# Moving the second half of the output projection ahead of the leftover transposes on TensorE, in a fused cross-attention and tree-FFN kernel

## The chip, the cores and the metric

The kernel runs on one core of one Trainium2 chip. The metric is the device time of one execution in microseconds. It is given as the median of the runs, and the profile comes from one further execution of the same program. The five engines of the core (TensorE, VectorE, ScalarE, GpSimd and SyncE) each work through a list of instructions in the order in which it was written, and wait for each other through semaphores.

## What is computed

The input x is 2 sequences of 2048 rows of 512 numbers. First comes cross attention with 16 heads of 32 columns to a context of 77 rows per sequence, then a feed-forward part that is a binary tree of depth 8:

```python
def _L0_xattn_ref(x_q, x_k, x_v, W_Q, b_Q, W_K, b_K, W_V, b_V, W_O, b_O):
    Q = (x_q @ W_Q + b_Q).reshape(B, L, H, dk).transpose(0, 2, 1, 3)
    K = (x_k @ W_K + b_K).reshape(B, S, H, dk).transpose(0, 2, 1, 3)
    V = (x_v @ W_V + b_V).reshape(B, S, H, dk).transpose(0, 2, 1, 3)
    scores = jnp.einsum('bhld,bhsd->bhls', Q, K) / jnp.sqrt(jnp.float32(dk))
    attn = jax.nn.softmax(scores, axis=-1)
    ctx = jnp.einsum('bhls,bhsd->bhld', attn, V)
    return ctx.transpose(0, 2, 1, 3).reshape(B, L, H * dk) @ W_O + b_O
...
x = x + _L0_xattn_ref(_layernorm(x), ctx_1024, ctx_1024, ...)
x = x + _L0_ffn_ref(_layernorm(x), ...)   # gates, leaf probabilities, leaf values, Wout
```

## The kernel before

The 4096 rows of x stay on the chip as 32 tiles of 128 rows. Part A does the attention tile by tile, part B the feed-forward part in 16 pairs of tiles. The change is in part A alone.

Float32 accuracy is made from float16 products: each operand is split into a high and a low half and multiplied in three passes (`PASSES`), so one product of a chunk is three matmuls. The high half is made by ScalarE (a copy to float16) and the low half by VectorE or GpSimd (the value less its high half).

A tile has 16 heads in four groups g = 0 to 3 of four heads. Part A is software-pipelined, and every engine has its own `body(i, ...)`, which is called for i = -2 to 33. The two batches are two loops of two tiles per turn, for i = 2 to 15 and 18 to 29; i = 16, 17 and 30 on are written out. I call the call with number i body i, and in the loops the even bodies are the first of their turn and the odd ones the second. In body i TensorE runs, in the order of the code:

- g = 0: `scores(i, 0)` (L381, 3 matmuls of 308 columns); `probs_T(i-1, 3)` (L394, 3 float32 transposes of the last group's probabilities of the tile before); `pv(i-1, 2)` (L406, 9 small matmuls, probabilities times values); `project(i-2, [2, 3])` (L455, 6 matmuls of 512 columns, the second half of the output projection of the tile before that); `x_T(i+1)` (L419, 8 transposes of the next tile's normalised x).
- g = 1: `scores(i, 1)`, `probs_T(i, 0)`, `pv(i-1, 3)`, then `q_chunks(i+1, [0, 1])` (L430, 24 matmuls, the first half of the query projection of the next tile).
- g = 2: scores, `probs_T(i, 1)`, `pv(i, 0)`, then `q_chunks` [2], `ctx_T` half 0 (L443), `q_chunks` [3], `ctx_T` half 1.
- g = 3: scores, `probs_T(i, 2)`, `pv(i, 1)`, `project(i-1, [0, 1])` (L455, the first half of that projection).

Around the start of a body the other engines do this, each strictly in its written order:

- VectorE, g = 0: `row_max(i, 0)` (L766), `inverse_sums` (L789), `less_max(i, 0)` (L774), `probs_low(i-1, 3)` (L780, waits for ScalarE's high half), `context(i-1, 0)` (L795, the normalised context of heads 0 to 7), `residual(i-2)` (L814, waits for the projection's end). At g = 3 it does `q_bias(i+1)` (L802), which waits for the last query matmul of L430, and the normalisation of x for tile i+2.
- ScalarE: `probs_high(i-1, 3)` (L1034, waits for `probs_T`), `exp(i, 0)` (L1028), `ctx_high(i-1, 0)` (L1040, waits for `context`), and then `x_T_out(i+1)` (L1022), which takes the transposed x out of PSUM. `q_chunks(i+1, [0, 1])` waits for that copy and for `residual(i-2)`, since projection and queries share one PSUM bank (`qw_bank`).
- GpSimd: the low half of the next tile's x (L1205), for which `x_T` waits.

Body 31 (i = NT-1) has no further x to transpose or project; `leaf_values` (L545) stands there instead and waits for the residual of tile 29. Body 32 is written apart.

Of the kernel before, what the change touches and what calls it, by code (L numbers as in the profile page):

```python
# [51 lines left out]
def build(nc, x, ctxT, W_Q, b_Q, W_K, b_K, W_V, b_V, W_O, b_O, Wq, routersT, leafvT, WoutT, Wout_b,  # L52
          eye, eye16, ones_cols, out):
    ctx = ExitStack()
    with ctx:
# [123 lines left out]
        def wait(eng, s, v):  # L179

            if not isinstance(v, int) or v > 0:
                eng.wait_ge(s, v)
# [16 lines left out]
        def s_bank(n2):  # L199
            return bank[:, n2, 0:GS]  # L200
# [7 lines left out]
        def max_room(n):  # L208

            return (bank[:, 7, 0:256], bank[:, 5, 0:256], bank[:, 3, 0:256], bank[:, 1, GS:GS + 160],  # L210
                    bank[:, 0, GS:GS + 160], bank[:, 7, 0:256])[n]
# [23 lines left out]
        def has(i, *offs):  # L235

            return not isinstance(i, int) or all(0 <= i + o < NT for o in offs)
# [88 lines left out]
        def _(pe):  # L326
# [9 lines left out]
            def max_rows(n, c, at):  # L336

                if n == 0:
                    pe.wait_ge(consts_set, 32)
                    pe.wait_ge(ones_set, 1)  # L340
                pe.wait_ge(absmax_done, n + 1)
                nc.tensor.transpose(at[0:1, 0:P], am[:, c:c + 1], ident[:]).then_inc(maxT_mm, 1)

            def max_to_all(n, c, at):

                pe.wait_ge(max1_done, n + 1)
                nc.tensor.matmul(at[:, P:P + 1], ones_r[0:1, :], mx1[0:1, c:c + 1], start=True, stop=True).then_inc(maxB_mm, 1)
# [12 lines left out]
            def gates(ms):  # L360

                pe.wait_ge(fq_in, 16)
                pe.wait_ge(rt_in, 16)
                for m in ms:
                    for k in range(KC):
                        mm = nc.tensor.matmul(bank[:, 4 + m // 2, (m % 2) * 256:(m % 2) * 256 + NI],
                                              fq_f[:, k, m * P:(m + 1) * P], rt_f[:, k, :], start=(k == 0), stop=(k == KC - 1))
                if ms[-1] == KC - 1:
                    mm.then_inc(g_mm, 1)

            def scores(i, g, par, b):
                n = 4 * i + g
                if g % 2 == 0:
                    wait(pe, ql_done, 2 * i + g // 2 + 1)
                wait(pe, sub_done, n - 1)
                if isinstance(i, int) and (i, g) in ((0, 1), (TPB, 0)):
                    max_rows(3 + i // TPB, (WO_, G_)[i // TPB], max_room(3 + i // TPB))
                if isinstance(i, int) and (i, g) in ((0, 3), (TPB, 2)):
                    max_to_all(3 + i // TPB, (WO_, G_)[i // TPB], max_room(3 + i // TPB))
                for a, w in PASSES:  # L380
                    mm = nc.tensor.matmul(s_bank(n2(g)), qT[:, par, a, g, :], kd[:, b, w, g, :],  # L381
                                          start=(a == w == 0), stop=(w == 1))
                mm.then_inc(s_mm, 1)

            def n2(g):
                return g % 2

            def probs_T(i, g):
                n = 4 * i + g
                wait(pe, exp_done, n + 1)  # L390
                wait(pe, pTh_done, n - 1)
                wait(pe, pTl_done, n - 1)
                for c in range(RC):
                    mm = nc.tensor.transpose(pT_bank(n2(g))[:, c * P:(c + 1) * P], pr[:, n2(g), c * CR:(c + 1) * CR], ident[:])  # L394
                mm.then_inc(pT_mm, 1)
# [51 lines left out]
            def project(i, ks):  # L447
                if ks[0] == 0:
                    wait(pe, cxT_ready, i + 1)

                    wait(pe, qf_done, min(i + 3, NT) if isinstance(i, int) else i + 3)
                for k in ks:
                    for a, w in PASSES:
                        at = (a * KC + k) * P
                        mm = nc.tensor.matmul(qw_bank, cxT[:, at:at + P], wo_s[:, w, k, :],  # L455
                                              start=(k == a == w == 0), stop=(k == KC - 1 and w == 1))
                if ks[-1] == KC - 1:
                    mm.then_inc(wo_mm, 1)

            def body(i, par, b, b_before):  # L460
                if isinstance(i, int) and i == 0:
                    pe.wait_ge(kf_done, 1)
                    max_rows(2, V_, max_room(2))
                    gates([0])
                    max_to_all(2, V_, max_room(2))
                if isinstance(i, int) and i == NT:

                    b_x_T(0)
                    project(i - 2, [2, 3])
                    probs_T(i - 1, 3)  # L470
                    pv(i - 1, 2, b_before)
                    b_logits(0, 0, [0])
                    pv(i - 1, 3, b_before)
                    b_logits(0, 0, [1])
                    pe.wait_ge(cx_done, 2 * NT)
                    leaf_values(1, [0, 1])
                    ctx_T(i - 1, 0)
                    ctx_T(i - 1, 1)
                    project(i - 1, [0, 1, 2, 3])
                    b_x_T(1)  # L480
                    leaf_values(1, [2, 3])
                    return
                if isinstance(i, int) and i > NT:
                    return
                for g in range(NG):
                    if has(i, 0):
                        if isinstance(i, int) and i == TPB and g == 0:
                            pe.wait_ge(vd_in[1], 16 * VD_MOVES)
                        if isinstance(i, int) and i in (0, TPB) and g == 0:
                            pe.wait_ge(lo_set[K_], HG * (b + 1))  # L490
                        if isinstance(i, int) and i == 0 and g == 0:
                            pe.wait_ge(kf_done, 1)
                            pe.wait_ge(vf_done, 1)
                        scores(i, g, par, b)
                    if g == 0 and has(i, -1):
                        probs_T(i - 1, 3)
                    if g > 0 and has(i, 0):
                        probs_T(i, g - 1)
                    if g < 2 and has(i, -1):
                        pv(i - 1, g + 2, b_before)  # L500
                    if g >= 2 and has(i, 0):
                        if isinstance(i, int) and i == 0 and g == 2:
                            pe.wait_ge(vd_ones, 1)
                            pe.wait_ge(vd_in[0], 16 * VD_MOVES)
                            pe.wait_ge(gf_done, 1)
                        pv(i, g - 2, b)
                    if g < 2 and isinstance(i, int) and i == 0:
                        gates([[1, 2], [3]][g])
                    if g == 0:
                        if has(i, -2):  # L510
                            project(i - 2, [2, 3])
                        if has(i, 1):
                            x_T(i + 1, 1 - par)
                    if g == 1 and has(i, 1):
                        if isinstance(i, int) and i == -1:
                            pe.wait_ge(lo_set[WQ_], KC)
                        q_chunks(i + 1, [0, 1])
                    if g == 2:
                        if has(i, 1):
                            q_chunks(i + 1, [2])  # L520
                        if has(i, -1):
                            ctx_T(i - 1, 0)
                        if has(i, 1):
                            q_chunks(i + 1, [3])
                        if has(i, -1):
                            ctx_T(i - 1, 1)
                    if g in (1, 2) and isinstance(i, int) and i == NT - 1:
                        if g == 1:
                            pe.wait_ge(x2_done, NT - 2)
                        leaf_values(0, range(2 * g - 2, 2 * g))  # L530
                    if g == 3 and isinstance(i, int) and i == NT - 1:
                        pe.wait_ge(lv_copied, 1)
                    if g == 3 and has(i, -1):
                        if isinstance(i, int) and i == 1:
                            pe.wait_ge(lo_set[WO_], 2)
                        project(i - 1, [0, 1])
                        if isinstance(i, int) and i == 1:
                            pe.wait_ge(lo_set[WO_], KC)
# [773 lines left out]
```

## Time and profile before

| | us |
|---|---|
| median of 3 runs | 567.38 (566.78 to 569.23) |
| profiled execution | 567.18 |
| its span | 565.2 |
| TensorE busy | 496.4 (88%) |
| VectorE busy | 479.0 (85%) |
| ScalarE busy | 337.6 (60%) |
| GpSimd busy | 300.5 (53%) |

The span is the time from the first to the last instruction that the profile shows; some 2 us of the time lie around it. The timeline shows instructions with their start and length in us from the span's start. Equal instructions that follow each other are merged into one row; a bracket tells how long the engine sat idle before the row and who released it.

### The profile page before, as it was taken

Reading aid. Unit: us, or ns where it says so; the run is one execution under the profiler, and the core shown is the slowest. Engines: PE = TensorE matmul, PEld = TensorE weight load, DVE = VectorE, ACT = ScalarE, POOL = GpSimd, SP = SyncE. Lnnn points to the kernel's source line nnn. Section 1 sums busy time; section 2 is a strip of 40 time slices with the busy share of each in tenths; the row PEclk is TensorE's granted clock in tenths of the full one; section 3 lists DMA queues with packets and bytes.
Section 4 is the critical chain, followed back from the end, with each engine's and each line's share of the span. In section 5 each row is a group of like instructions: output and inputs, shape, how many; then the busy total and the mean of one; then the engine's idle time right before and its main releaser. Section 6 shows DMA issues by size and latency. Waiting matters only on the chain.

```text
span 565.2 us, 15849 instructions
## 1 busy us (share of the span) xinstructions
PE 496.4 (88%) x5426; PEld 372.8 (66%) x5426; DVE 479.0 (85%) x1033; ACT 337.6 (60%) x610; POOL 300.5 (53%) x405
## 2 busy tenths in 40 slices
PE   4669699999999999999999999999968778667796
PEld 4257577877877887777787788786645455544562
DVE  2476798989989889999998998999488999999985
ACT  1235566656656666666665666666666766566662
POOL 5214566455455555555545555555676757566550
PEclk9789699999999999999999999999997898997999
DMA  8904920000000000000000000000000101011013
GB/s 286 347 3 95 415 73 2 0 0 0 0 0 0 0 0 0 2 2 2 0 0 0 0 0 0 0 0 2 2 1 1 75 39 75 37 66 45 37 74 150
DMA packets 16244, 25.90 MB, mean 46 GB/s; under 512 B 6283, under 2 KB 9995, under 8 KB 15320
## 3 DMA queue, kind: packets, MB, share of 16 engines
q1 hardware_dynamic: 15928, 25.53, 12.5%
q8 instruction: 17, 0.28, 0.2%
q14 instruction: 11, 0.09, 0.0%
q10 hardware_dynamic: 288, 0.00, 0.0%
HBM read 16.83 MB, written 8.39 MB: 45 GB/s over the span
## 4 chain that ended last, share of the span: by engine, by line
PE 49%; DVE 30%; issue 11%; ACT 5%; DMA 2%; DVEq 1%; SPq 1%; POOL 1%; ACTq 0%; POOLq 0%
PE bank L430 15%; DVE wv_f L953 11%; PE bank L455 7%; PE bank L394 6%; PE bank L406 5%; PE bank L381 5%; DVE cT L802 4%; DVE df L774 3%; ACT pr L1028 3%; DVE st L919 2%; PE bank L419 2%; DVE wk_f L935 2%; PE bank L604 2%; DMA ident<-in_eye 2%; PE bank L576 2%
## 5 line engine op out<-in xcount | busy, mean ns | idle before, releaser
L1028 ACT ACTIVATE pr<-df,dq 128x308 f32<-128x308 f32 x128 | 70.7, 553 | 74.2 <-DVE df L774 74.1
L430 PE MATMUL bank<-xT,wq_s 128*128 128x128 f16 x1536 | 102.3, 220 | 1.8 <-ACT xT L1022 1.7
L455 PE MATMUL bank<-wo_s,v_room 128*128 128x512 f16 x384 | 93.2, 379 | 1.2 <-ACT v_room L1045 1.1
L430 PEld LDWEIGHTS bank<-xT,wq_s 128*128 128x128 f16 x1536 | 89.3, 98 | 2.4 <-ACT xT L1022 1.3
L953 DVE TENSOR_TENSOR wv_f<-wv_f 128x8 f32<-128x8 f32 (+6 forms) x112 | 81.7, 729 | 3.9
L1214 POOL TENSOR_TENSOR cxh<-cx,cxh 128x256 f16<-128x256 f32 x64 | 43.2, 675 | 65.7 <-ACT cxh L1040 65.6
L381 PE MATMUL bank<-kd,qT 128*128 128x308 f16 x384 | 72.4, 298 | 4.5 <-DVE kd L694 3.9
L1034 ACT ACTIVATE pT<-bank 103x384 f16<-103x384 f32 x128 | 62.8, 491 | 21.6 <-PE bank L394 15.5
L394 PE MATMUL bank<-ident,pr 128*103 128x128 f32 x384 | 65.4, 280 | 10.9 <-ACT pr L1028 10.7
L604 PE MATMUL bank<-lv_s,v_room 128*128 128x512 f16 x192 | 51.3, 424 | 24.9 <-DVE wk_f L935 23.2
L780 DVE TENSOR_TENSOR pT<-bank,pT 103x384 f16<-103x384 f32 x128 | 69.4, 542 | 4.3 <-ACT pT L1034 4.1
L1201 POOL TENSOR_TENSOR qT<-cT,qT 128x256 f16<-128x256 f32 x64 | 43.4, 679 | 47.5 <-DVE qT L809 47.5
L394 PEld LDWEIGHTS bank<-ident,pr 128*103 128x103 f32 x384 | 51.4, 170 | 24.2 <-ACT pr L1028 12.6
L766 DVE TENSOR_REDUCE mx<-bank 128x4 f32<-128x308 f32 x128 | 60.0, 469 | 6.4 <-PE bank L381 6.1
L774 DVE TENSOR_TENSOR df<-bank,mx 128x308 f32<-128x308 f32 x128 | 59.5, 465 | 3.7
L406 PE MATMUL bank<-vd,pT 103*128 103x66 f16 x1152 | 56.4, 194 | 0.0
L406 PEld LDWEIGHTS bank<-vd,pT 103*128 103x128 f16 x1152 | 50.5, 98 | 6.4 <-issue 5.2
L1205 POOL TENSOR_TENSOR xnh<-xn,xnh 128x512 f16<-128x512 f32 x32 | 37.7, 1177 | 31.4 <-ACT xnh L1017 31.4
L455 PEld LDWEIGHTS bank<-wo_s,v_room 128*128 128x128 f16 x384 | 33.1, 97 | 32.2 <-ACT v_room L1045 1.2
L604 PEld LDWEIGHTS bank<-lv_s,v_room 128*128 128x128 f16 x192 | 19.3, 106 | 50.9 <-DVE wk_f L935 19.6
L576 PE MATMUL bank<-g_s,xT 128*128 128x255 f16 x384 | 47.9, 284 | 4.4 <-ACT xT L1116 4.4
L381 PEld LDWEIGHTS bank<-kd,qT 128*128 128x128 f16 x384 | 33.7, 99 | 18.0 <-DVE kd L694 4.0
(106 smaller groups left out, 881.7 us busy)
## 6 DMA issues: line engine op xcount, KB each, us to landing
out_x<-wk_f SPq DMA_DIRECT2D x15, 512.0 KB, 2.6
xs<-in_x SPq DMA_DIRECT2D x7, 1024.0 KB, 10.9
wk_f<-in_W_K SPq DMA_DIRECT2D x4, 256.0 KB, 4.7
wq_f<-in_W_Q SPq DMA_DIRECT2D x1, 1024.0 KB, 7.9
wv_f<-in_W_V SPq DMA_DIRECT2D x1, 1024.0 KB, 9.5
xs<-in_x SPq DMA_DIRECT2D x2, 512.0 KB, 10.4
wo_f<-in_W_O SPq DMA_DIRECT2D x1, 1024.0 KB, 12.4
fq_f<-in_Wq SPq DMA_DIRECT2D x1, 1024.0 KB, 12.1
```

What stands on the lines that cost most here:

```text
L381: mm = nc.tensor.matmul(s_bank(n2(g)), qT[:, par, a, g, :], kd[:, b, w, g, :], start=(a == w == 0), stop=(w == 1))
L394: mm = nc.tensor.transpose(pT_bank(n2(g))[:, c * P:(c + 1) * P], pr[:, n2(g), c * CR:(c + 1) * CR], ident[:])
L406: mm = nc.tensor.matmul(o_bank(g // 2)[:, at:at + 2 * VW], pT[0:CR, n2(g), a, c * P:(c + 1) * P], vd[0:CR, c, b, w, g, :, :], start=(g % 2 ...
L430: mm = nc.tensor.matmul(qw_bank[:, m * P:(m + 1) * P], wq_s[:, w, k, m * P:(m + 1) * P], xT[:, 0, at:at + P], start=(n == k == 0), stop=(n ...
L455: mm = nc.tensor.matmul(qw_bank, cxT[:, at:at + P], wo_s[:, w, k, :], start=(k == a == w == 0), stop=(k == KC - 1 and w == 1))
L604: mm = nc.tensor.matmul(bank[:, at_bank + t, :], lT[:, at:at + P], lv_s[:, w, c, :], start=(c == a == w == 0), stop=(c == LC - 1 and w == 1))
L766: nc.vector.tensor_reduce(mx[:, g % 2, :], s_of(g), AX_X, ALU.max).then_inc(max_done, 1)
L774: nc.vector.tensor_tensor(df[:, g % 2, :].rearrange("p (h s) -> p h s", h=HG), s_of(g), mx[:, g % 2, :].unsqueeze(2).to_broadcast([P, HG, ...
L780: nc.vector.tensor_tensor(pT[0:CR, g % 2, 1, :], pT_bank(g % 2), pT[0:CR, g % 2, 0, :], ALU.subtract).then_inc(pTl_done, 1)
L953: nc.vector.tensor_tensor(dst[:, :, 0:2 * n].rearrange("p t (n s) -> p t n s", s=2), src[:, :, 0:n].unsqueeze(3).to_broadcast([P, 2, n, 2] ...
L1028: nc.scalar.activation(pr[:, g % 2, 0:GS], df[:, g % 2, :], ACT.Exp, scale=dq[:, DQ_EXP:DQ_EXP + 1]).then_inc(exp_done, 1)
L1034: nc.scalar.activation(pT[0:CR, g % 2, 0, :], pT_bank(g % 2), ACT.Copy).then_inc(pTh_done, 1)
```

## The change

In TensorE's `body`, `project(i - 2, [2, 3])` moves from behind `pv(i - 1, 2)` to right behind `scores(i, 0)`, ahead of `probs_T(i - 1, 3)`. It is the same for every i from 2 to 31. No instruction is added or removed, no wait is changed, and the lists of the other engines stay as they are.

```diff
@@ -492,6 +492,8 @@
                             pe.wait_ge(kf_done, 1)
                             pe.wait_ge(vf_done, 1)
                         scores(i, g, par, b)
+                    if g == 0 and has(i, -2):
+                        project(i - 2, [2, 3])
                     if g == 0 and has(i, -1):
                         probs_T(i - 1, 3)
                     if g > 0 and has(i, 0):
@@ -507,8 +509,6 @@
                     if g < 2 and isinstance(i, int) and i == 0:
                         gates([[1, 2], [3]][g])
                     if g == 0:
-                        if has(i, -2):
-                            project(i - 2, [2, 3])
                         if has(i, 1):
                             x_T(i + 1, 1 - par)
                     if g == 1 and has(i, 1):
```

TensorE at the start of an odd body in the loop, before (`qT` and `kd` are queries and keys, `wo_s` the output weights, `pr` the probabilities, `pT` their transpose, `xnh` the normalised x):

```order
L381 MATMUL bank<-kd,qT 128x308 [waits sub_done]
L381 MATMUL bank<-kd,qT 128x308 x2
L182 REGISTER_ALU
L394 MATMUL bank<-ident,pr 103x128 [waits pTl_done,pTh_done,exp_done]
L394 MATMUL bank<-ident,pr 103x128 x2
L406 MATMUL bank<-vd,pT 128x66 [waits cx_done,pTl_done,pTh_done]
L406 MATMUL bank<-vd,pT 128x66 x8
L455 MATMUL bank<-wo_s,v_room 128x512 x6
L182 REGISTER_ALU
L419 MATMUL bank<-ident,xnh 128x128 [waits cxT_ready,xnl_done,xnh_done]
L419 MATMUL bank<-ident,xnh 128x128 x7
```

and now:

```order
L381 MATMUL bank<-kd,qT 128x308 [waits sub_done]
L381 MATMUL bank<-kd,qT 128x308 x2
L455 MATMUL bank<-wo_s,v_room 128x512 x6
L182 REGISTER_ALU
L394 MATMUL bank<-ident,pr 103x128 [waits pTl_done,pTh_done,exp_done]
L394 MATMUL bank<-ident,pr 103x128 x2
L406 MATMUL bank<-vd,pT 128x66 [waits cx_done,pTl_done,pTh_done]
L406 MATMUL bank<-vd,pT 128x66 x8
L182 REGISTER_ALU
L419 MATMUL bank<-ident,xnh 128x128 [waits cxT_ready,xnl_done,xnh_done]
L419 MATMUL bank<-ident,xnh 128x128 x7
```

The six matmuls L455 stand two steps earlier; L394 and L406, the transposes and the product of the groups left over, stand behind them, and L419 has L406 instead of L455 ahead of it.

ScalarE at the same place, the same before and now: `pT` written is the high half of the leftover group's probabilities, `pr` the exponentials of the new tile, `cxh` the high half of the context, `xT` the transposed x.

```order
L1034 ACTIVATE pT<-bank 103x384 [waits pv_mm,pT_mm]
L182 ISA
L182 REGISTER_ALU [waits sub_done]
L1028 ACTIVATE pr<-df,dq 128x308 [waits pT_mm]
L182 ISA
L1040 ACTIVATE cxh<-cx 128x256 [waits cxT_mm,cx_done]
L1022 ACTIVATE xT<-bank 128x512 [waits q_mm,xT_mm]
L1034 ACTIVATE pT<-bank 103x384 [waits pv_mm,pT_mm]
```

VectorE at the same place, also unchanged (`cx` is the context, `xs` the tile with the residual added):

```order
L766 TENSOR_REDUCE mx<-bank 128x4 [waits s_mm]
L182 ISA
L789 RECIPROCAL rden<-bank 128x8 [waits pv_mm]
L182 REGISTER_ALU [waits max_done]
L774 TENSOR_TENSOR df<-bank,mx 128x308 [waits exp_done]
L780 TENSOR_TENSOR pT<-bank,pT 103x384 [waits pTh_done]
L182 REGISTER_ALU
L182 REGISTER_ALU [waits rden_done]
L795 TENSOR_TENSOR cx<-bank,rden 128x256 [waits cxl_done]
L814 ISA [waits xb_done,wo_mm]
L814 SCALAR_TENSOR_TENSOR xs<-bank,dq,xs 128x512
```

Nothing moves on these two engines. What moved is the instruction that L1034 waits for through `pT_mm`: it now comes behind six matmuls of 512 columns.

## Rows read from the trace of the kernel before

**Rows 1.** The page's first part: busy us, share of span, instructions.
```profile
PE 496.4 (88%) x5426; PEld 372.8 (66%) x5426; DVE 479.0 (85%) x1033; ACT 337.6 (60%) x610; POOL 300.5 (53%) x405
```

**Rows 2.** Timeline, `q_bias` of bodies 1 and 30: start, us, engine, line, operation, tiles.
```profile
70.27 0.69 DVE L802 TENSOR_TENSOR cT<-bank,bq_c 128x512 f32<-128x512 f32 x1 [0.65 <-PE bank L430]
...
384.07 0.66 DVE L802 TENSOR_TENSOR cT<-bank,bq_c 128x512 f32<-128x512 f32 x1
```

**Rows 3.** Timeline of an odd body in the loop, from `q_bias` to `q_bias`.
```profile
254.66 0.69 DVE L802 TENSOR_TENSOR cT<-bank,bq_c 128x512 f32<-128x512 f32 x1 [0.67 <-PE bank L430]
...
256.87 0.56 PE L381 MATMUL bank<-kd,qT 128*128 128x308 f16 x3
...
257.61 0.57 PE L394 MATMUL bank<-ident,pr 128*103 128x128 f32 x3 [0.18 <-ACT pr L1028]
...
258.35 1.16 POOL L1205 TENSOR_TENSOR xnh<-xn,xnh 128x512 f16<-128x512 f32 x1 [1.02 <-ACT xnh L1017]
...
258.45 1.46 PE L455 MATMUL bank<-wo_s,v_room 128*128 128x512 f16 x6
...
259.75 0.61 PE L419 MATMUL bank<-ident,xnh 128*128 128x128 f16 x8
...
259.89 0.42 ACT L1040 ACTIVATE cxh<-cx 128x256 f16<-128x256 f32 x1 [0.16 <-DVE cx L795]
...
260.19 0.56 PE L381 MATMUL bank<-kd,qT 128*128 128x308 f16 x3
...
260.39 0.60 ACT L1022 ACTIVATE xT<-bank 128x512 f32<-128x512 f32 x1
...
260.58 0.49 PE L394 MATMUL bank<-ident,pr 128*103 128x128 f32 x3
...
261.19 1.51 PE L430 MATMUL bank<-xT,wq_s 128*128 128x128 f16 x24
...
265.38 0.69 DVE L802 TENSOR_TENSOR cT<-bank,bq_c 128x512 f32<-128x512 f32 x1 [0.53 <-PE bank L430]
```

**Rows 4.** Timeline of body 32, where a projection stands ahead of leftover transposes.
```profile
398.62 1.46 PE L455 MATMUL bank<-wo_s,v_room 128*128 128x512 f16 x6
...
399.91 0.49 PE L394 MATMUL bank<-ident,pr 128*103 128x128 f32 x3
...
400.44 0.49 ACT L1034 ACTIVATE pT<-bank 103x384 f16<-103x384 f32 x1 [0.60 <-PE bank L394]
...
401.89 0.42 ACT L1040 ACTIVATE cxh<-cx 128x256 f16<-128x256 f32 x1 [0.95 <-DVE cx L795]
```

**Rows 5.** Timeline of body 18, from `ctx_high` to the query matmuls.
```profile
249.48 0.42 ACT L1040 ACTIVATE cxh<-cx 128x256 f16<-128x256 f32 x1 [0.16 <-DVE cx L795]
...
249.81 0.58 ACT L1022 ACTIVATE xT<-bank 128x512 f32<-128x512 f32 x1
...
250.44 1.51 PE L430 MATMUL bank<-xT,wq_s 128*128 128x128 f16 x24
```

**Rows 6.** Timeline of an even body in the loop, the one after rows 3.
```profile
267.60 0.56 PE L381 MATMUL bank<-kd,qT 128*128 128x308 f16 x3
...
268.51 0.55 PE L394 MATMUL bank<-ident,pr 128*103 128x128 f32 x3 [0.35 <-ACT pr L1028]
...
269.17 0.49 ACT L1034 ACTIVATE pT<-bank 103x384 f16<-103x384 f32 x1 [0.17 <-PE bank L394]
...
272.06 1.51 PE L430 MATMUL bank<-xT,wq_s 128*128 128x128 f16 x24
...
276.26 0.69 DVE L802 TENSOR_TENSOR cT<-bank,bq_c 128x512 f32<-128x512 f32 x1 [0.54 <-PE bank L430]
```

**Rows 7.** Timeline of body 31, without `x_T` and `q_chunks`.
```profile
386.44 0.57 PE L381 MATMUL bank<-kd,qT 128*128 128x308 f16 x3
...
388.86 0.42 ACT L1040 ACTIVATE cxh<-cx 128x256 f16<-128x256 f32 x1 [0.24 <-DVE cx L795]
...
389.00 0.75 DVE L814 SCALAR_TENSOR_TENSOR xs<-bank,dq,xs 128x512 f32<-128x512 f32 x1 [0.17 <-PE bank L455]
```

## The prediction

> **What bounds the kernel now.** I read the page's first part first: TensorE is busy for 88% of the span and no other engine for more [rows 1]. That share mixes two parts, so I took the chain of waits next, which in part A runs mostly along TensorE, and then the timeline of single tiles. The clock that matters is `q_bias`, once a tile: VectorE stands idle for half a microsecond ahead of it and is released by TensorE's last query matmul [rows 3, 6], so the other engines start each tile anew from TensorE. From body 1 to body 30 it runs from 70.27 to 384.07, which is 313.8 us for 29 tiles or 10.82 us a tile [rows 2]. Two kinds alternate: 265.38 - 254.66 = 10.72 us where the odd body starts within, and 276.26 - 265.38 = 10.88 us where the even one does [rows 3, 6].
>
> Within a tile TensorE waits at one place. Scores, transposes and PV of g = 1 need 261.19 - 260.19 = 1.00 us from start to start, the same work of g = 0 needs 258.45 - 256.87 = 1.58 us [rows 3]: the transposes wait for the exponentials of the tile before, and PV for its low half. That is 0.58 us in odd bodies, some 0.74 in even ones (0.16 us longer), on average 0.66. This is what stands to be filled.
>
> **What the change does.** It removes and adds no instruction. It moves the six projection matmuls, which take 259.75 - 258.45 = 1.30 us [rows 3] and wait for nothing new, into that gap. They are longer than the gap. The transposes L394 then start at scores + 0.39 + 1.30 us (0.39 us for three score matmuls: 260.58 - 260.19). In the odd body of rows 3 that is 256.87 + 1.69 = 258.56, not 257.61: 0.95 us later.
>
> Who waits for them: ScalarE's `probs_high` (L1034), and in ScalarE's list behind it `exp`, `ctx_high` (L1040) and `x_T_out` (L1022); on VectorE `probs_low` (L780), and behind it `context`, for which `ctx_high` waits. Without `x_T_out` no query matmul L430 can start, and L430 leads to the next `q_bias`. So the leftover transposes have a path of their own to the bound of the tile, and the question is its slack.
>
> Its length can be read where the kernel already has this order. In body 32 a half projection starts at 398.62, the transposes behind it at 399.91, `probs_high` at 400.44, and `ctx_high` at 401.89: 3.27 us from the projection's first matmul to `ctx_high` [rows 4]. From `ctx_high` to `x_T_out` it is 0.33 us and from there to L430 0.63 us where TensorE's own x transposes are long done [rows 5]. (The 0.50 us of rows 3 between L1040 and L1022 is no price of ScalarE: L419 ends at 259.75 + 0.61 = 260.36, and L1022 starts 0.03 us behind.) From the scores of g = 0 to L430 the new path is 0.39 + 3.27 + 0.33 + 0.63 = 4.62 us.
>
> Before, L430 started 261.19 - 256.87 = 4.32 us after the scores in the odd body [rows 3] and 272.06 - 267.60 = 4.46 us in the even one [rows 6]. In even bodies ScalarE takes up the transposes later: 268.51 + 0.55 = 269.06, and L1034 starts at 269.17, 0.11 us behind, against 0.04 us in rows 4 (399.91 + 0.49 to 400.44). That adds 0.07, so the new path is 4.69 us there. L430 starts later by 4.62 - 4.32 = **0.30 us** in odd and by 4.69 - 4.46 = **0.23 us** in even bodies. Everything from L430 to the next scores is TensorE's own row of matmuls or starts from it, so the delay recurs in every tile.
>
> What else moves I cost at nothing, with this cover. `residual` finds its projection done (six matmuls that end 1.2 us earlier) and comes right behind `context`; in the odd body of rows 3 it would end at about 260.49 - 0.08 + 0.75 = 261.2 us (`context` ends 0.04 us before `ctx_high` at 260.53, the residual overlaps it by some 0.08 us and takes 0.75 us as in rows 7), before L430 at 261.49. VectorE takes up its delay in the 0.53 us idle ahead of `q_bias` [rows 3]. `x_T` would be reached at 256.87 + 1.00 + 1.30 = 259.17, but GpSimd's low half ends only at 258.35 + 1.16 = 259.51 [rows 3], so it starts near 259.63, 0.12 us earlier than before; that gain vanishes, as L430 waits for ScalarE anyway. If the idle ahead of `q_bias` were used up, another 0.1 us a tile would be lost.
>
> ScalarE and VectorE run strictly in order in this trace: in rows 3 no L1022 stands ahead of its L1040, though nothing in L1022's own waits asks for that. By the Trainium skill ("TensorE: Matmul & The Clock Gate", the table at its head) both have a strict first-in-first-out queue of 8, while TensorE's may pull weight loads ahead; the rows agree, and the sum is the same by both.
>
> The sum: 29 tiles at the mean of 0.30 and 0.23, 0.265 us, are 7.7 us. Body 31 has its own price, since it has less slack there: `ctx_high` stands 388.86 - 386.44 = 2.42 us behind the scores [rows 7], and would stand 0.39 + 3.27 = 3.66 us behind them, 1.24 us more; the residual waits 0.17 us for TensorE now and no longer then, so VectorE's next groups start some 1.1 us later, and the row of waits to the end of part A hangs on them. 7.7 + 1.1 = 8.8 us, so the profiled execution goes from 567.18 to 576.0 us, and the median, 0.2 us higher, from 567.38 to about **576 us**. Bodies 2, 16 and 17 aren't regular and I count them like the rest; a few tenths each way.
>
> The bounds of the one uncertain price: the least for `ctx_high` to `x_T_out` is rows 5's 0.33 us, the most the 0.50 us of rows 3. With 0.50 each tile loses 0.17 us more, 4.9 us, and the time is 581 us. I take 0.33, as the row of rows 3 has another releaser.
>
> **The rivals.**
>
> *The gap is filled and TensorE gains.* For it: TensorE has the largest share [rows 1], and the gap is real. If nothing but TensorE's row counted, 29 x 0.66 = 19.1 us would go, and the time would be 548 us. The Trainium skill's "Perfetto Trace Analysis" (Optimization Strategy) says to look for the gaps of the most-contended engine and to make what blocks it start sooner or end faster; read as filling the gap, it gives this rival. Even then GpSimd's low half holds `x_T` as worked out: 0.12 us gained in odd, 0.28 in even bodies, 0.20 x 29 = 5.8 us, so 561.5 us. It decides if the new path to L430 is shorter than 4.32 - 0.12 = 4.20 us, 0.4 us less than rows 4 and 5 add up to. Against it stands that their rows are of the same instructions. This is the rival on the other side.
>
> *No change.* The path comes out at 4.3 to 4.5 us, in the slack of today: L430 starts as before, TensorE's 0.66 us of waiting is only moved to behind `x_T`, and body 31 alone costs its 1.1 us: 568.5 us.
>
> *A greater loss.* `x_T_out` comes 0.50 us behind `ctx_high`, or VectorE's delay outlasts its idle time ahead of `q_bias`: 0.43 us a tile, 12.5 us, and body 31: 581 us.
>
> *The change doesn't do what it says.* The rows of the order show the six matmuls moved; I give this no chance of its own.
>
> **How the numbers follow.** Forecast (0.2 to 0.35 us a tile lost, 572 to 579 us): 0.66. Greater loss (580 to 584): 0.16. No change (567 to 570): 0.09. Gain (548 to 564): 0.09. A measurement of this kernel can tell about 0.5%, 2.8 us, from no change. The predicted time is the forecast's, 576 us. The range reaches up to 582, over the greater loss, and down to 570, over half of what lies between forecast and no change, and leaves out the gain and the ends of the others. Faster by over 0.5%: 0.08; within 0.5%: 0.08; slower by over 0.5%: 0.84.
>
> **What would show it.** In the new trace there would be a period of `q_bias` near 11.02 us (odd) and 11.11 us (even); L394 starting 0.95 us later behind the scores, with no wait of its own; L1040 3.66 us behind the scores; L1022 0.33 us behind L1040 and a wait of L430 for ScalarE's L1022 of about 0.4 us in each tile (TensorE would get there at 259.63 + 0.44 + 1.00 = 261.07), where there was none; VectorE waiting over half a microsecond for L1034 ahead of L780; L814 without a wait. If L430 doesn't wait for L1022, or the period is under 10.8 us, the forecast is wrong at the path's length; if L1022 stands over 0.4 us behind L1040, its second piece is mis-sized. If the periods are right and the total isn't, the irregular bodies are what I mis-sized.

## The result, and the profile after

The changed kernel runs in 579.63 us in the median of 4 runs (579.04 to 579.82), the kernel before beside it in 568.31 us. The ratio is 1.0189, with a 95% interval of 1.0141 to 1.0238: slower by 1.9%. The profiled execution has a span of 577.7 us, 12.5 us more than before.

The page of the changed kernel, first part and three groups of its fifth part (busy us, mean ns, then the idle time of the engine ahead of them and its releaser):

```profile
PE 494.5 (86%) x5426; PEld 379.0 (66%) x5426; DVE 479.4 (83%) x1033; ACT 329.2 (57%) x610; POOL 302.1 (52%) x405
...
L430 PE MATMUL bank<-xT,wq_s 128*128 128x128 f16 x1536 | 103.1, 221 | 11.4 <-ACT xT L1022 11.3
...
L1034 ACT ACTIVATE pT<-bank 103x384 f16<-103x384 f32 x128 | 62.5, 489 | 48.3 <-PE bank L394 44.5
...
L780 DVE TENSOR_TENSOR pT<-bank,pT 103x384 f16<-103x384 f32 x128 | 69.7, 544 | 23.3 <-ACT pT L1034 23.3
```

The same two groups before:

```profile
L430 PE MATMUL bank<-xT,wq_s 128*128 128x128 f16 x1536 | 102.3, 220 | 1.8 <-ACT xT L1022 1.7
...
L780 DVE TENSOR_TENSOR pT<-bank,pT 103x384 f16<-103x384 f32 x128 | 69.4, 542 | 4.3 <-ACT pT L1034 4.1
```

TensorE's busy time is nearly what it was [rows 1]. L430 waits 11.3 us for ScalarE's L1022, where it was 1.7, and VectorE's L780 waits 23.3 us for L1034, where it was 4.1. The idle time counts from the modelled end of a matmul, so the wait of L430 is understated there.

The clock of the tile, `q_bias` of bodies 1 and 30, against [rows 2]:

```profile
72.10 0.69 DVE L802 TENSOR_TENSOR cT<-bank,bq_c 128x512 f32<-128x512 f32 x1 [1.56 <-PE bank L430]
...
394.34 0.69 DVE L802 TENSOR_TENSOR cT<-bank,bq_c 128x512 f32<-128x512 f32 x1
```

That is 322.24 us for 29 tiles instead of 313.80. The odd body that answers to [rows 3]:

```profile
261.52 0.69 DVE L802 TENSOR_TENSOR cT<-bank,bq_c 128x512 f32<-128x512 f32 x1 [0.67 <-PE bank L430]
...
263.73 0.56 PE L381 MATMUL bank<-kd,qT 128*128 128x308 f16 x3
...
264.12 1.46 PE L455 MATMUL bank<-wo_s,v_room 128*128 128x512 f16 x6
...
265.22 1.16 POOL L1205 TENSOR_TENSOR xnh<-xn,xnh 128x512 f16<-128x512 f32 x1 [1.02 <-ACT xnh L1017]
...
265.42 0.49 PE L394 MATMUL bank<-ident,pr 128*103 128x128 f32 x3
...
265.94 0.49 ACT L1034 ACTIVATE pT<-bank 103x384 f16<-103x384 f32 x1 [0.80 <-PE bank L394]
...
266.47 0.56 DVE L780 TENSOR_TENSOR pT<-bank,pT 103x384 f16<-103x384 f32 x1 [0.54 <-ACT pT L1034]
...
266.48 0.61 PE L419 MATMUL bank<-ident,xnh 128*128 128x128 f16 x8 [0.29 <-issue]
...
267.27 0.74 DVE L814 SCALAR_TENSOR_TENSOR xs<-bank,dq,xs 128x512 f32 x1
...
267.39 0.42 ACT L1040 ACTIVATE cxh<-cx 128x256 f16<-128x256 f32 x1 [0.52 <-DVE cx L795]
...
267.64 0.44 PE L406 MATMUL bank<-vd,pT 103*128 103x66 f16 x9
...
267.71 0.58 ACT L1022 ACTIVATE xT<-bank 128x512 f32<-128x512 f32 x1
...
268.35 1.51 PE L430 MATMUL bank<-xT,wq_s 128*128 128x128 f16 x24 [0.27 <-ACT xT L1022]
...
272.55 0.69 DVE L802 TENSOR_TENSOR cT<-bank,bq_c 128x512 f32<-128x512 f32 x1 [0.65 <-PE bank L430]
```

The projection (264.12) follows the scores without a gap and the transposes (265.42) follow it: the old wait is gone. But from there the chain runs down without slack: L1034, L780, `context`, L1040 at 267.39, L1022 at 267.71, L430 at 268.35, which is 4.62 us behind the scores instead of 4.32. TensorE started the PV of g = 1 (L406) at 267.64 and would have been at L430 at 267.92, since L430 came 0.28 us behind that PV before the change; it waits 0.43 us. `x_T` (266.48) stood idle for 0.29 us; the bracket names no releaser, but GpSimd's low half (L1205), for which it waits, ends at 265.22 + 1.16 = 266.38. The period is 272.55 - 261.52 = 11.03 us. The even body behind it, against [rows 6]:

```profile
274.77 0.56 PE L381 MATMUL bank<-kd,qT 128*128 128x308 f16 x3
...
276.46 0.49 PE L394 MATMUL bank<-ident,pr 128*103 128x128 f32 x3
...
277.07 0.49 ACT L1034 ACTIVATE pT<-bank 103x384 f16<-103x384 f32 x1 [0.90 <-PE bank L394]
...
279.47 1.51 PE L430 MATMUL bank<-xT,wq_s 128*128 128x128 f16 x24 [0.36 <-ACT xT L1022]
...
283.68 0.69 DVE L802 TENSOR_TENSOR cT<-bank,bq_c 128x512 f32<-128x512 f32 x1 [0.66 <-PE bank L430]
```

L430 stands 4.70 us behind the scores, and the period is 11.13 us. ScalarE's L1034 starts 0.12 us behind the end of the transposes here (276.46 + 0.49 = 276.95), 0.03 us in the odd body. Body 31, against [rows 7], and the half projection of body 32, against [rows 4]:

```profile
396.68 0.57 PE L381 MATMUL bank<-kd,qT 128*128 128x308 f16 x3
...
400.23 0.74 DVE L814 SCALAR_TENSOR_TENSOR xs<-bank,dq,xs 128x512 f32<-128x512 f32 x1
...
400.35 0.42 ACT L1040 ACTIVATE cxh<-cx 128x256 f16<-128x256 f32 x1 [0.52 <-DVE cx L795]
...
410.10 1.46 PE L455 MATMUL bank<-wo_s,v_room 128*128 128x512 f16 x6
```

`ctx_high` stands 3.67 us behind the scores instead of 2.42, and from `q_bias` of body 30 to that projection it is 15.76 us instead of 398.62 - 384.07 = 14.55.

So 8.44 us of the span come from the 29 tiles and 1.21 us from body 31, 9.65 us together. The other 2.8 us lie where the change moved nothing. `q_bias` of body 1 comes at 72.10 instead of 70.27, 1.83 us later before the first moved instruction runs. Some 1.0 us lies behind the half projection of body 32: 167.6 us to the end of the span instead of 166.6. In the twelve kernels of this study that last stretch took 166.2 to 168.8 us, longest in n5 (168.8) and shortest in e10 (166.2), which has all six matmuls ahead, so it doesn't follow the change. In the stretch of the value projection the granted clock differed. The windows of 20 to 31 us, before and after (busy us of TensorE, its weight loads, VectorE, ScalarE, GpSimd; then the clock as a share of 2.4 GHz, DMA share, GB/s):

```profile
20.00:31.00 11.00, 10.22 (x41) 4.38 (x42) 6.20 (x12) 4.18 (x8) 3.12 (x9) 0.84 0.71 265
```

```profile
20.00:31.00 11.00, 11.00 (x26) 4.10 (x26) 4.68 (x12) 2.85 (x5) 3.13 (x9) 0.70 0.72 270
```

Body 1 differed too. From 53 to 70 us the granted clock was 0.70 before and 0.63 after, and the first twelve query matmuls of its g = 2 (L430) took 0.83 us before and 1.44 us after. Six of the twelve kernels have the same instructions on all engines up to there: the two, n5, n4, e2 and e4. In them `q_bias` of body 1 came between 69.64 and 72.10 us, the earlier the higher the clock from 20 to 31 us (0.87 for the first, 0.70 for the last). That window doesn't decide alone: e1 and e5, alike up to there, had 0.86 and 0.74 and came at 69.55 and 69.18. What sets the clock of a start is not settled, nor is how much of this spread would appear between executions of one kernel, as each was profiled once. The comparisons below therefore rest on the periods of regular bodies, nearly all of which repeat within some 0.02 us, and on the sum of the 29 tiles. That sum holds the period of body 2, which came out between 11.0 and 11.7 us.

### The profile page after: what moved, and what is told of

Read it like the earlier page. It is cut to its first block, busy times and chain, and to the rows that moved or that the text cites. A ratio compares the mean times of both kernels' runs of the same rounds, so it can differ in the third digit from the quotient of the medians.

```text
span 577.7 us, 15849 instructions
## 1 busy us (share of the span) xinstructions
PE 494.5 (86%) x5426; PEld 379.0 (66%) x5426; DVE 479.4 (83%) x1033; ACT 329.2 (57%) x610; POOL 302.1 (52%) x405
## 4 chain that ended last, share of the span: by engine, by line
PE 53%; DVE 24%; issue 9%; ACT 8%; DMA 2%; DVEq 1%; SPq 1%; POOL 1%; ACTq 0%; POOLq 0%
PE bank L430 16%; PE bank L455 14%; DVE wv_f L953 12%; PE bank L381 7%; PE bank L394 5%; ACT xT L1022 3%; PE bank L406 3%; ACT pT L1034 3%; DVE wk_f L935 2%; DVE cx L795 2%; PE bank L443 2%; DVE st L919 2%; DMA ident<-in_eye 2%; PE bank L356 2%; PE bank L604 1%
## 5 line engine op out<-in xcount | busy, mean ns | idle before, releaser
L430 PE MATMUL bank<-xT,wq_s 128*128 128x128 f16 x1536 | 103.1, 221 | 11.4 <-ACT xT L1022 11.3
L430 PEld LDWEIGHTS bank<-xT,wq_s 128*128 128x128 f16 x1536 | 89.4, 99 | 15.4 <-ACT xT L1022 14.4
L455 PE MATMUL bank<-wo_s,v_room 128*128 128x512 f16 x384 | 93.2, 379 | 1.1 <-ACT v_room L1045 1.1
L1034 ACT ACTIVATE pT<-bank 103x384 f16<-103x384 f32 x128 | 62.5, 489 | 48.3 <-PE bank L394 44.5
L780 DVE TENSOR_TENSOR pT<-bank,pT 103x384 f16<-103x384 f32 x128 | 69.7, 544 | 23.3 <-ACT pT L1034 23.3
L953 DVE TENSOR_TENSOR wv_f<-wv_f 128x8 f32<-128x8 f32 (+6 forms) x112 | 84.1, 751 | 3.9
L394 PE MATMUL bank<-ident,pr 128*103 128x128 f32 x384 | 63.9, 276 | 4.0 <-ACT pr L1028 4.0
L774 DVE TENSOR_TENSOR df<-bank,mx 128x308 f32<-128x308 f32 x128 | 60.8, 475 | 3.7
L394 PEld LDWEIGHTS bank<-ident,pr 128*103 128x103 f32 x384 | 54.0, 171 | 13.8 <-ACT pr L1028 5.5
L455 PEld LDWEIGHTS bank<-wo_s,v_room 128*128 128x128 f16 x384 | 35.2, 98 | 33.8 <-ACT v_room L1045 1.2
L406 PE MATMUL bank<-vd,pT 103*128 103x66 f16 x1152 | 56.6, 194 | 0.0
L1205 POOL TENSOR_TENSOR xnh<-xn,xnh 128x512 f16<-128x512 f32 x32 | 37.7, 1178 | 32.2 <-ACT xnh L1017 32.2
L406 PEld LDWEIGHTS bank<-vd,pT 103*128 103x128 f16 x1152 | 53.0, 98 | 1.8 <-issue 0.2
L576 PE MATMUL bank<-g_s,xT 128*128 128x255 f16 x384 | 46.1, 278 | 4.0 <-ACT xT L1116 4.0
```

Source lines behind the costliest of these rows:

```text
L406: mm = nc.tensor.matmul(o_bank(g // 2)[:, at:at + 2 * VW], pT[0:CR, n2(g), a, c * P:(c + 1) * P], vd[0:CR, c, b, w, g, :, :], start=(g % 2 ...
L430: mm = nc.tensor.matmul(qw_bank[:, m * P:(m + 1) * P], wq_s[:, w, k, m * P:(m + 1) * P], xT[:, 0, at:at + P], start=(n == k == 0), stop=(n ...
L774: nc.vector.tensor_tensor(df[:, g % 2, :].rearrange("p (h s) -> p h s", h=HG), s_of(g), mx[:, g % 2, :].unsqueeze(2).to_broadcast([P, HG, ...
L780: nc.vector.tensor_tensor(pT[0:CR, g % 2, 1, :], pT_bank(g % 2), pT[0:CR, g % 2, 0, :], ALU.subtract).then_inc(pTl_done, 1)
L953: nc.vector.tensor_tensor(dst[:, :, 0:2 * n].rearrange("p t (n s) -> p t n s", s=2), src[:, :, 0:n].unsqueeze(3).to_broadcast([P, 2, n, 2] ...
L1034: nc.scalar.activation(pT[0:CR, g % 2, 0, :], pT_bank(g % 2), ACT.Copy).then_inc(pTh_done, 1)
```

## The experiments

Theory: the loss is the path from the late transposes L394 over L1034, L780, `context`, L1040 and L1022 to L430. Rivals: VectorE's later groups, or TensorE itself being slower in the new order. (Odd and even are the periods of regular bodies, the fourth column is `q_bias` of body 1 to body 30, in us.)

| kernel | odd | even | 29 tiles | median |
|---|---|---|---|---|
| before | 10.72 | 10.88 | 313.80 | 568.3 |
| the change: six matmuls ahead | 11.03 | 11.13 | 322.24 | 579.63 |
| e1: and `x_T_out` first | 10.83 | 10.93 | 316.67 | 571.82 |
| e1b: `x_T_out` first, old order | 10.72 | 10.88 | 314.14 | 568.21 (one run) |
| e5: e1 and `residual` first | 10.58 | 10.59 | 308.13 | 561.24 |
| n5: five ahead | 10.82 | 10.92 | 316.81 | 573.95 (one run) |
| n4: four ahead | 10.60 | 10.70 | 310.84 | 567.35 (one run) |
| e2: three ahead | 10.58 | 10.59 | 308.62 | 563.07 |
| e4: the change, body 31 as before | 11.03 | 11.13 | 322.69 | 577.04 (one run) |
| e3: e2 and `x_T` behind `scores(i, 1)` | 10.45 | 10.57 | 307.02 | 561.74 |
| e9: e3 and `x_T_out` first | 10.45 | 10.57 | 306.16 | 560.96 |
| e10: e5 and `x_T` behind `scores(i, 1)` | 10.45 | 10.53 | 305.66 | 559.66 |

**e1 and e1b: cut the path at ScalarE.** The same edit in the changed kernel and in the one before:

```diff
                     if g == 1 and has(i, 1):
                         x_T_out(i + 1)
+                    if g == 1 and has(i, -1):
+                        ctx_high(i - 1, 0)
...
-                    if g == 0 and has(i, -1):
-                        ctx_high(i - 1, 0)
```

> The changed kernel, with one edit on ScalarE: x_T_out(i+1) (L1022 of the kernel before) stands ahead of ctx_high(i-1, 0) instead of behind it. My theory is that the loss of the change is the path L394, L1034, L780, L795, L1040, L1022, L430; this edit cuts it between L795 and L1022. L430 is then held by TensorE and x_T alone, 4.20 us behind the scores of g = 0, and the period of q_bias falls from 11.03 and 11.13 to 10.62 us in odd and even bodies; with body 31 still 1.2 us longer than before the change, 562.5 us. Rival 1, the loss sits on VectorE (its groups of g = 0 and 1 come later and with them exp and the transposes): then the edit changes little, period near 11.05, 578 us. Rival 2, TensorE itself is slower in the new order (weight loads or memory traffic next to the 512-column matmuls): also 578 us, with the matmul rows spaced wider.

> The control to e1: the same edit on ScalarE in the kernel before the change. There L1022 starts 0.03 us behind the end of x_T (L419) in odd bodies, so nothing should move: period 10.72 and 10.88 us, time within 1 us of the kernel before. If ScalarE's order as such is worth something, as rival 1 of e1 would have to say for e1's gain, it shows here too: 562 us.

The edit took 5.6 us off the 29 tiles in the changed kernel and nothing in the old order (the regular periods are the same; of 314.14 against 313.80 body 2 makes 0.56 us, and body 18 takes 0.21 back). The ratio to the kernel before is 1.0051 (1.0027 to 1.0076). ScalarE's order as such is worth nothing. Nor is TensorE slower by itself: in the changed kernel its six matmuls take 265.42 - 264.12 = 1.30 us, as in [rows 3], and from L430 to `q_bias` it is 4.20 us where it was 4.19. But the period came to 10.83 us, not 10.62. The even body of e1 shows why:

```profile
268.79 0.56 PE L381 MATMUL bank<-kd,qT 128*128 128x308 f16 x3
...
272.23 0.60 ACT L1022 ACTIVATE xT<-bank 128x512 f32<-128x512 f32 x1 [0.21 <-PE bank L419]
...
272.41 0.74 DVE L814 SCALAR_TENSOR_TENSOR xs<-bank,dq,xs 128x512 f32 x1
...
273.30 1.50 PE L430 MATMUL bank<-xT,wq_s 128*128 128x128 f16 x24 [0.19 <-DVE xs L814]
```

L1022 ends at 272.83, and L430 still starts only at 273.30, behind L814, which ends at 273.15: L430 also waits for `residual(i-2)`, and that stands on VectorE behind `probs_low` and `context`, so it hangs on the same late transposes. It is a second path, 0.2 us shorter than the first.

**e5: cut both.** On top of e1:

```diff
+                    if g == 0 and has(i, -2) and not (isinstance(i, int) and i > NT):
+                        residual(i - 2)
                     if g == 0 and has(i, -1):
                         probs_low(i - 1, 3)
                         context(i - 1, 0)
...
-                    if g == 0 and has(i, -2) and not (isinstance(i, int) and i > NT):
-                        residual(i - 2)
```

> e1 recovered only two thirds: L430 was held there by residual(i-2) on VectorE (L814), 4.43 us behind the scores in odd bodies, a second path from the late transposes that ran 0.2 us below the first. Here, on top of e1, residual(i-2) stands ahead of probs_low(i-1, 3) on VectorE, in the idle time that the change makes there, so that both paths from the leftover transposes to L430 are cut. My theory (the two paths are the whole loss): L430 is held by TensorE's own row, 4.20 us behind the scores, period near 10.60 us in odd and even bodies, sum of the 29 tiles 308 us instead of 322.2, time about 562 us. Rival: each cut uncovers the next wait and the order costs TensorE in any case: period stays at 10.85, 570 us.

The period fell to 10.58 and 10.59 us, the sum to 308.13, the ratio to 0.9865 (0.9825 to 0.9905). With all six matmuls ahead of the transposes the kernel is faster than before once neither path reaches L430. (`residual` ahead of `probs_low` was not run in the old order.)

```profile
263.13 0.56 PE L381 MATMUL bank<-kd,qT 128*128 128x308 f16 x3
...
265.23 0.74 DVE L814 SCALAR_TENSOR_TENSOR xs<-bank,dq,xs 128x512 f32 x1
...
265.86 0.61 PE L419 MATMUL bank<-ident,xnh 128*128 128x128 f16 x8 [0.27 <-issue]
...
266.58 0.60 ACT L1022 ACTIVATE xT<-bank 128x512 f32<-128x512 f32 x1 [0.23 <-PE bank L419]
...
267.30 0.89 PE L430 MATMUL bank<-xT,wq_s 128*128 128x128 f16 x13
```

L814 runs in VectorE's new idle time, L1022 0.72 us behind the start of `x_T`, and L430 4.17 us behind the scores, at the end of TensorE's own row. (The view ends at 268 us, so its L430 row counts 13 of the 24 matmuls.) What is left is the 0.27 us ahead of `x_T`, put down to GpSimd's low half as above.

**n5, n4 and e2: the dose.** `project(i - 2, [2, 3])` is split behind the fifth, fourth or third matmul; the rest stays behind `pv`:

```diff
-                        project(i - 2, [2, 3])
+                        project(i - 2, [2])
+                        project(i - 2, [3], PASSES[:2])
...
+                        if has(i, -2):
+                            project(i - 2, [3], PASSES[2:])
```

(n4 with 1 for 2; e2 has neither of the two slices and the whole of chunk 3 behind. `project` takes the passes as an argument here, and signals its end behind the last of them.)

> Five of the six projection matmuls ahead of the leftover transposes, the sixth behind pv. By my theory each matmul ahead of them costs 0.217 us a tile once the path is the bound: L430 stands 0.39 + 5 x 0.217 + 1.97 + 0.33 + 0.63 = 4.41 us behind the scores in odd bodies (4.62 in the changed kernel), periods 10.82 and 10.92 us. A rival by which the loss comes from having the projection there at all gives 11.03 and 11.13 again.

> Four matmuls ahead: 4.19 us from the scores to L430 over the path in odd bodies, the same as TensorE's own row there (4.20), so the period would be 10.60 us in odd and 0.05 to 0.1 us more in even bodies: the crossing point between gain and loss. Below it (three ahead, e2) there is nothing more to gain from fewer.

> Only three of the six projection matmuls (k = 2) stand ahead of the leftover transposes, the other three (k = 3) stay where all six stood before. By my theory the path of the transposes then starts 0.65 us earlier than in the changed kernel: L394 0.39 + 0.65 = 1.04 us behind the scores, L1034 and L780 with it at 2.1 us, where VectorE is busy anyway until 2.1 us, so L1040 is where it was before any change (3.0 us behind the scores), and TensorE's waiting of 0.6 us is filled. x_T is then held by GpSimd's low half, 0.12 us earlier than before in odd and 0.28 us in even bodies: period 10.62 us, 29 x -0.20 = -5.8 us, body 31 +0.4: 561.8 us against 567.2. Rival 1 and 2 of e1: half of the loss, 573 us. If the order as such is at fault, it is slower than before at all events.

From six to five and from five to four the odd period falls by 0.21 and 0.22 us, the length of one matmul, and from four to three by 0.02. So each matmul costs its full length until the path is shorter than TensorE's row, and the crossing lies at four in odd bodies; in even ones four still cost 0.1 us more. e2, with ratio 0.9927 (0.9897 to 0.9957), gains 0.14 us in odd and 0.29 us in even bodies, less than the gaps held; `x_T` is then held by GpSimd. Its odd body next to the changed kernel's (lines are two higher here):

```profile
264.07 0.56 PE L381 MATMUL bank<-kd,qT 128*128 128x308 f16 x3
...
264.47 0.81 PE L455 MATMUL bank<-wo_s,v_room 128*128 128x512 f16 x3
...
265.12 0.49 PE L394 MATMUL bank<-ident,pr 128*103 128x128 f32 x3
...
267.17 0.42 ACT L1042 ACTIVATE cxh<-cx 128x256 f16<-128x256 f32 x1 [0.25 <-DVE cx L797]
...
267.52 0.60 ACT L1024 ACTIVATE xT<-bank 128x512 f32<-128x512 f32 x1
...
268.24 1.50 PE L430 MATMUL bank<-xT,wq_s 128*128 128x128 f16 x24
```

The transposes start 1.05 us behind the scores, L1040 3.10 us, and L430 4.17 us behind them with no wait for L1022.

**e4: body 31 in the old order.**

```diff
-                    if g == 0 and has(i, -2):
+                    if g == 0 and has(i, -2) and not (isinstance(i, int) and i == NT - 1):
                         project(i - 2, [2, 3])
...
+                        if isinstance(i, int) and i == NT - 1:
+                            project(i - 2, [2, 3])
```

> The changed kernel, but body 31 in the old order. Only the stretch from q_bias of body 30 to the half projection of body 32 should change: 15.76 us in the changed kernel, 14.55 before; my theory says 14.55 again and periods of 11.03 and 11.13 untouched, so 1.2 us less in the span. If the extra 1.2 us were only the echo of the loop's delay it would stay at 15.76.

Periods as in the changed kernel, and the half projection of body 32:

```profile
408.11 1.46 PE L455 MATMUL bank<-wo_s,v_room 128*128 128x512 f16 x6
```

With `q_bias` of body 30 at 393.60 that is 14.51 us instead of 15.76. Body 31 has its own 1.2 us.

**e3, e9 and e10: a version that beats both.** In all three `x_T` goes where TensorE has something to do while GpSimd finishes:

```diff
                         scores(i, g, par, b)
+                    if g == 1 and has(i, 1):
+                        x_T(i + 1, 1 - par)
...
-                        if has(i, 1):
-                            x_T(i + 1, 1 - par)
```

> As e2, and x_T(i+1) moves from the end of g = 0 to behind scores(i, 1), so that TensorE has the scores to do while GpSimd finishes the low half. By my theory TensorE's order is then without a wait until L430: x_T at the same time, but scores(i, 1) already done, and L430 held by L1022 alone: 0.39 + 2.37 + 0.61 + 0.04 + 0.63 = 4.04 us behind the scores (x_T starts 2.76 us behind them), period 10.45 us, 29 x -0.355 = -10.3 us, body 31 +0.4: 557.3 us. Rival: VectorE, busy 9.7 us a tile, becomes the bound; then q_bias has no idle time ahead of it and the period stays near 10.6 us, 562 us.

> e3 (three matmuls ahead, x_T behind scores(i, 1)) with e1's edit on ScalarE, x_T_out ahead of ctx_high. e3 ran at 10.45 us in odd but 10.57 us in even bodies, where x_T_out stood 0.39 us behind ctx_high. My theory: with that cut even bodies fall to about 10.47 us too, by 0.1 x 14 = 1.4 us in all: sum of the 29 tiles 305.6 us instead of 307.0, time 558 to 561 us. Rival: GpSimd's low half alone holds x_T in both kinds and even bodies stay at 10.57.

> The changed kernel's TensorE order with all six matmuls ahead, both paths cut as in e5 (x_T_out ahead of ctx_high, residual ahead of probs_low), and x_T behind scores(i, 1). e5 ran at 10.58 us with x_T waiting some 0.3 us for GpSimd. If only that wait was left, the period is 10.45 us, sum 304 us, time 558 us: the change as it stands would be worth 1.8% with these three edits. Rival: the late transposes now hold scores(i, 1)'s row maximum on VectorE or exp(i, 0), and with them the transposes of the tile; period stays 10.55.

e3 (0.9883, 0.9849 to 0.9917) reached 10.45 us in odd bodies as expected, and 10.57 in even ones. Its sum came out 3.5 us above the 303.5 expected, some 2.5 of them in bodies 2, 16, 17 and 18. For the even ones I blamed `ctx_high`, but e9 (0.985, 0.981 to 0.9889) left them at 10.57: that was wrong. What e9 shows is this, in an even and then an odd body (lines are two higher here):

```profile
265.73 0.61 PE L419 MATMUL bank<-ident,xnh 128*128 128x128 f16 x8
...
266.46 0.60 ACT L1024 ACTIVATE xT<-bank 128x512 f32<-128x512 f32 x1 [0.64 <-PE bank L419]
...
276.27 0.61 PE L419 MATMUL bank<-ident,xnh 128*128 128x128 f16 x8
...
276.92 0.60 ACT L1024 ACTIVATE xT<-bank 128x512 f32<-128x512 f32 x1 [0.53 <-PE bank L419]
```

ScalarE takes the transposed x up 0.12 us behind the end of `x_T` in even bodies and 0.04 us in odd ones, and L430 follows L1024 by 0.65 us in both. The same 0.08 us stands between the end of the leftover transposes and L1034, 0.11 or 0.12 us in the even and 0.03 or 0.04 us in the odd bodies of the loops, in all twelve kernels. Why ScalarE is later in even bodies stays open. e10 (0.9832, 0.9793 to 0.9871) has the lowest sum, 305.66, though 1.7 us above what was expected. Its even body (lines are one lower here):

```profile
264.68 0.54 ACT L1027 ACTIVATE pr<-df,dq 128x308 f32<-128x308 f32 x1
...
264.73 0.61 PE L419 MATMUL bank<-ident,xnh 128*128 128x128 f16 x8
...
265.28 0.57 PE L394 MATMUL bank<-ident,pr 128*103 128x128 f32 x3
...
265.45 0.60 ACT L1021 ACTIVATE xT<-bank 128x512 f32<-128x512 f32 x1 [0.22 <-PE bank L419]
...
266.10 1.51 PE L430 MATMUL bank<-xT,wq_s 128*128 128x128 f16 x24
```

L430 starts 0.65 us behind L1021, so the copy of the transposed x holds it here as well. `exp(i, 0)` ends at 265.22 and the transposes of the tile start at 265.28, 0.11 us later than the x transposes' eight steps of 0.055 us would let them: with all six ahead, the exponentials come close behind. All five of e2, e3, e5, e9 and e10 beat the kernel before. The intervals of e3, e5, e9 and e10 overlap, so these four are not told apart; e2's lies above those of e9 and e10.

## Why the prediction was right, point by point

- **What bounds the kernel, and the gap.** Right: 0.58 and some 0.74 us of waiting were put there (0.72 in the even body of rows 6, where L455 starts 1.72 us behind the scores), and e2 and e5 got 0.14 and 0.29 us of them, as much as GpSimd's low half leaves (0.12 and 0.28 were worked out).
- **The new path.** 4.62 us from scores to L430 in odd and 4.69 in even bodies were forecast, 4.62 and 4.70 measured; periods of 11.02 and 11.11 against 11.03 and 11.13. The rows of body 32 [rows 4] had the price because the old kernel already ran this order there once. L1022 came 0.32 us behind L1040, so the lower bound of 0.33 was the right choice, and the greater loss with 0.50 us was not: that distance in [rows 3] had been `x_T`'s.
- **The strict order.** No row shows L1022 ahead of L1040, and e1, which changes only that order, moves the period by 0.20 us. This agrees with the Trainium skill ("TensorE: Matmul & The Clock Gate", the table at its head) on the queues of ScalarE and VectorE.
- **What was costed at nothing.** `residual` ends at 268.01, 0.34 us before L430 starts, so it costs nothing, as forecast. The prediction had it right behind `context`, 0.3 us ahead of L430, and so on the same path, but drew nothing from that: it is next in line by 0.2 us, and e1's expectation missed for this. Cutting one path would have been credited with 0.4 us a tile and gives 0.2.
- **The sum.** 9.65 us are the change's in the profiled execution, against 8.8. The 29 tiles lost 8.44 us where 7.7 were forecast. Some 0.5 of the difference is in regular bodies, 0.31 and 0.25 us each where it was 0.30 and 0.23. The rest is in bodies 2, 16, 17 and 18, which were counted like the others and lost 0.24, 0.43, 0.63 and 0.04 us. In body 16 L430 had stood only 4.20 us behind the scores and now stands at 4.62 like the others. In body 17 ScalarE has one more operation (L991) between L1040 and L1022, which had cost nothing before, and L430 went from 4.21 to 5.01 us, 0.17 us of which the body made up later. Body 31 lost 1.21 us (1.1 forecast). The larger miss, 2.8 us, lies ahead of body 2 and in part B; the prediction had no term for that, and the median, 11.3 us above the one beside it, holds a part of it too. So 579.6 us by itself lies between the forecast's own 572 to 579 and the greater loss's 580 to 584; it is the periods and L1022's 0.32 us that decide for the forecast.
- **The gain as a rival.** The Trainium skill's "Perfetto Trace Analysis" (Optimization Strategy) says to find the gaps of the most-contended engine and to make what blocks it start sooner or complete faster. Read as filling the gap, as this rival did, it fails here for the size of what was put in: 1.30 us into 0.58. With 0.65 us (e2) the kernel gains, though only 0.14 us of the 0.58 in odd bodies.

## What to carry to other kernels

Before moving work into an engine's gap, compare its length with the gap: what is longer pushes the work behind it, and the excess counts in full as soon as that work's consumers have no slack (here 0.22 us per matmul from the fifth on). List everything that hangs on the pushed work through the order of other engines' queues, not only through semaphores, and find the second-latest path too, since cutting the latest alone gives only the distance between them. An order that already runs once elsewhere in the kernel, as in a tail, prices the new one closely.

## What the runs showed that was not expected

- A start-up that differs by 2.5 us among six programs with the same instructions ahead of body 2 (`q_bias` of body 1 at 69.64 to 72.10 us), while the periods of regular bodies repeat within some 0.02 us. The value projection took 8.65 us at a granted clock of 0.84 before and 10.12 us at 0.70 after, over the same 16 matmuls.
- Even bodies, the first of a loop's turn, stay 0.08 to 0.12 us longer in e1, e3, e9, e10, n4 and n5, where L430 hangs on ScalarE or VectorE, and not in e2 and e5, where GpSimd's low half and TensorE's own row hold L430 in both kinds.
